# Narrower position logits and a moved attention finish in a fused attention and mixture-of-experts layer

### What is the reference?

```python
x = x + attn(layernorm(x))                  # 16 heads of 64, 4096 keys, model width 1024
#   content = q @ k.T / 8
#   offsets = clip(j - i, -128, 128) + 128   # 257 values
#   rp      = q @ Wr.T + br                  # 257 position logits for each query
#   pos     = rp[i, offsets[i, j]]
#   out     = softmax(content + pos) @ v
x = x + ffn(layernorm(x))                   # 2 shared experts, 16 routed, top 4, width 512
#   gate    = softmax(x @ router.T), kept for the top 4, else 0
#   ffn     = sum of down(gelu(up(x))) [* gate for the routed experts]
```

### What was edited?

The position-logit matmul makes the 257 different columns alone. VectorE copies them to columns 128 to 384 of the SBUF row, and fills the 128 columns in front and the 127 behind by copies that broadcast the first and the last of the 257 from PSUM; a drain stands before the signal. The finish of the last group is called after the eight gate products of the first routed expert (e == 2), no longer after the gate computation.

```diff
@@ def tensor_rp(E, g, r):
-        mm(E, PP[n % 2][:, :],
+        mm(E, PP[n % 2][:, 0:257],
            qaug[g % 2][r // 4][0:68, VB * 512 + j * 128:VB * 512 + (j + 1) * 128],
-           wraug[0:68, :], True, True).then_inc(t_rp, 1)
+           wraug[0:68, 128:385], True, True).then_inc(t_rp, 1)
@@ def vector_rp(E, g):
-            E.tensor_copy(rpsb[:, r * 512:(r + 1) * 512], PP[n % 2][:, :]).then_inc(v_rp, 1)
+            E.tensor_copy(rpsb[:, r * 512 + 128:r * 512 + 385], PP[n % 2][:, 0:257])
+            E.tensor_copy(rpsb[:, r * 512:r * 512 + 128],
+                          PP[n % 2][:, 0:1].to_broadcast([128, 128]))
+            E.tensor_copy(rpsb[:, r * 512 + 385:(r + 1) * 512],
+                          PP[n % 2][:, 256:257].to_broadcast([128, 127]))
+            E.drain().then_inc(v_rp, 1)
@@ def vector_program(E):
             if th == 0:
                 for k in range(7):
                     vector_route(E, 0, k)
-                vector_finish(E, NG - 1)
             for i in range(8, 16):
                 vector_down(E, th, 0, i)
@@
                 if th == 0 and e == NE - 1:
                     vector_gateT(E, 1)
+                if th == 0 and e == 2:
+                    vector_finish(E, NG - 1)
                 if e > 2:
                     for i in range(16):
                         vector_down(E, th, e - 1, i)
```

### Where does the old version spend its time?

The page is one execution under the profiler, slowest core; times in us unless marked ns, Lnnn a source line. Parts: engine busy times, 40 slices in busy tenths (PEclk is TensorE's granted clock), DMA queues, the critical chain, the costliest instruction groups (busy, mean ns, idle before and its releaser), DMA issues.

```text
span 2578.1 us, 36136 instructions; the slowest of 8 cores (2573.1 to 2578.1 us)
## 1 busy us (share of the span) xinstructions
PE 2435.1 (94%) x11631; PEld 1062.3 (41%) x11860; DVE 1414.1 (55%) x1899; ACT 1360.5 (53%) x1603; POOL 135.7 (5%) x142
## 2 busy tenths in 40 slices
PE   2999997999999999999999988999999999999999
PEld 0333442444444444444444433444444444444444
DVE  3555572455555444444445577566666545655656
ACT  2433432899999998999999971231311112111111
POOL 3000011000000000000000000000000000000000
PEclk8999997999999999999999999999999999999999
DMA  9332326634342434242423232644444467456454
GB/s 186 106 99 90 101 84 180 164 71 99 75 99 67 107 75 107 75 107 71 103 75 85 69 62 30 106 74 83 89 87 74 66 139 109 76 85 98 76 85 103
DMA packets 188343, 240.86 MB, mean 93 GB/s; under 512 B 9634, under 2 KB 142050, under 8 KB 186116
## 3 DMA queue, kind: packets, MB, share of 16 engines
q0 software_dynamic: 64784, 98.80, 23.4%
q1 hardware_dynamic: 123380, 139.74, 19.5%
HBM read 257.02 MB, written 63.50 MB: 124 GB/s over the span
## 4 chain that ended last, share of the span: by engine, by line
PE 85%; DVE 4%; DMA 4%; DVEq 3%; issue 2%; ACT 2%; SPq 0%; ACTq 0%; POOLq 0%
PE SP L421 50%; PE OB L421 14%; PE OA L421 12%; PE PP L421 9%; DMA big<-e_hbm 1%; DVE edgt L790 1%; DVEq L792 1%; ACT bfc L1131 1%; DMA f32s<-wdnT 1%; DVE big L900 1%; DMA big<-rp_hbm 1%; DMA rp_hbm<-f32s 0%; ACT f32c L1089 0%; DMA f32c<-brpad 0%; DVEq L837 0%
## 5 line engine op out<-in xcount | busy, mean ns | idle before, releaser
L1131 ACT ACTIVATE bfc<-SP 128x1024 bf16<-128x1024 f32 x1024 | 1006.1, 1023 | 94.9 <-PE SP L421 67.2
L421 PE MATMUL SP<-big 66*128 66x512 bf16 (+4 forms) x3000 | 786.2, 354 | 18.1 <-DVE x_own L909 7.6
L421 PE MATMUL SP<-big,f32s 128*128 128x512 bf16 x2822 | 634.9, 379 | 18.2 <-DVE x_own L909 5.4
L1089 ACT ACTIVATE f32c<-SP 128x512 f32<-128x512 f32 x256 | 152.5, 597 | 672.5 <-PE SP L421 653.7
L421 PEld LDWEIGHTS SP<-big,f32s 128*128 128x128 bf16 x2880 | 280.7, 98 | 357.6 <-issue 22.3
L421 PEld LDWEIGHTS SP<-big 66*128 66x128 bf16 (+1 forms) x3008 | 252.3, 97 | 415.9 <-issue 272.0
L421 PE MATMUL OB<-bfc,f32s 128*128 128x512 bf16 x1023 | 389.6, 381 | 12.8 <-DVE edgt L791 6.9
L421 PE MATMUL OA<-bfc,f32s 128*128 128x512 bf16 x921 | 352.2, 382 | 24.3 <-DVE edgt L790 15.8
L900 DVE TENSOR_TENSOR big<-f32c,bfc 128x512 bf16<-128x512 f32 x256 | 176.2, 692 | 263.2 <-ACT f32c L1089 249.9
L704 DVE CAST f32s<-PP 128x512 bf16<-128x512 f32 x256 | 177.0, 692 | 138.5 <-PE PP L421 135.9
L909 DVE TENSOR_TENSOR x_own<-x_own,SP 128x512 f32<-128x512 f32 x288 | 194.2, 686 | 72.2 <-PE SP L421 70.5
(11 more groups left out here) (143 smaller groups left out, 1683.9 us busy)
## 6 DMA issues: line engine op xcount, KB each, us to landing
f32s<-wupT POOLq DMA_DIRECT2D x36, 1024.0 KB, 14.9
rp_hbm<-f32s SPq DMA_DIRECT2D x32, 1024.0 KB, 5.2
big<-rp_hbm SPq DMA_DIRECT2D x32, 768.0 KB, 5.4
big<-wdnT POOLq DMA_DIRECT2D x18, 1024.0 KB, 10.0
f32s<-wdnT POOLq DMA_DIRECT2D x18, 1024.0 KB, 10.4
big<-q_hbm SPq DMA_DIRECT2D x64, 256.0 KB, 6.0
x_own<-xT SPq DMA_DIRECT2D x4, 2048.0 KB, 11.9
big<-xT SPq DMA_DIRECT2D x4, 2048.0 KB, 12.2
```

The source lines that it names most:

```text
L421: return E.matmul(dst, lhsT, rhs, start=start, stop=stop, skip_group_check=True)
L1089: E.activation(dst, UP[u % 2], AF.Gelu).then_inc(s_u, 1)
L1131: E.activation(pch[c % 4], SP[c % 2][:, :], AF.Exp).then_inc(s_exp, 1)
```

### How long did it take before?

| what | value |
|---|---|
| time, median of 3 runs | 2581.55 us (2581.52 to 2610.02) |
| profiled execution: its time, span | 2579.65 us, 2578.1 us |
| TensorE busy | 2435.1 us, 94% |
| VectorE busy | 1414.1 us, 55% |
| ScalarE busy | 1360.5 us, 53% |
| exponentials (line 1131), 1024 | 1006.1 us, idle before them 94.9 us |
| copies of position logits (line 704), 256 | 177.0 us, 692 ns each |
| position-logit matmuls, gates and others into PP, 753 in the trace | 179.3 us, 384 ns each |

### Faster or slower?

Run time went down by 1.3%.

The kernel became faster by 1.3%: the ratio to the kernel before is 0.9872, 95% interval 0.9826 to 0.9918. The times compared are 2550.41, 2552.97 and 2554.09 us, against 2581.52, 2581.55 and 2583.19 us before (the medians over all six, 2650.82 against 2596.15 us, hold runs in which the cores of one die were slower at a lower granted clock).

A forecast was written before the change was run, and what follows sets the result against it. The prediction took ScalarE to bound attention and the last finish to lie on the path that sets the end. It summed 2581.5 - 10 + 1.5 + 0.5 to about 2573.5 us, range 2568 to 2580.

The forecast's parts named there:

- ScalarE sets the pace, so fewer TensorE columns are worth nothing: In attention, ScalarE takes 1.01 us a step; 255 fewer TensorE columns, about 0.1 us a step, become idle time: gain 0.
- VectorE's longer copies: In attention, three copies replace one of 0.69 us, 0.9 to 1.05 us an item, fitting the step: loss 0 to 1 us.
- The moved finish: In the expert stage, removing TensorE's wait and slow matmuls gains about 10 us; the new place costs 1 to 2 us.
- the slow matmuls: In the gate stage, eight matmuls after TensorE's 7.17 us wait take 3.57 us, 1.89 before it; about 3 us falls away.
- The way to slower: In attention, reads and drain cost 1.5 us an item, TensorE waits 2.6 us in 31 groups: near 2653 us; over 2% slower: 0.03.

### Why was the prediction wrong on the size, and right on the finish?

The forecast was 2573.5 us with a range of 2568 to 2580; it took about 2553 us. The direction was right; about 21 us were missing in the sum.

**Attention: "ScalarE sets the pace, so fewer TensorE columns are worth nothing". This step failed.** The forecast read ScalarE's row "25 exponentials in 25.23 us" as work without a gap and took its mean, 1.01 us, as ScalarE's own pace. The row was a merged one and held two paces. In the eight steps of each group that also carry a position-logit matmul, TensorE ran five matmuls of 512 columns back to back, 1.08 us a step; ScalarE was busy there for only 8.25 of 8.68 us, and its exponentials started 1.08 us apart too. In most of the row's other steps they start 0.92 and 0.99 us apart in turn, 0.956 on the mean. A cut of 0.1 us in a step of 1.08 therefore counts in full: 8 x 0.1 = 0.8 us a group. Measured: 25.23 to 24.41 us, 0.82, in one group, and 21.8 us over 28 groups (936.9 to 915.1 us), 0.78 a group.

**Nor did ScalarE set the pace of those other steps.** An exponential has a duration of 1.02 us, but the next can start 0.92 us after it. What takes 0.956 us a step is a round between TensorE and ScalarE: the logits go to two PSUM tiles in turn, the matmuls that fill a tile start 0.14 us after the end of the exponential that empties it, take 0.59 us, and the next exponential from that tile starts 0.15 us later, 1.91 us for two steps. The change took TensorE's step to 0.98 us, just above this floor. That is read from the traces; no run changed the round by itself.

**TensorE's pace in the eight steps is the main cause, shown by four runs.** With the narrow matmul and its copies alone, these 28 groups of attention took 915.1 us and the ratio was 0.9916; with the finish alone they took 936.9; with the three copies but a matmul of 512 columns 936.9 too, ratio 1.0011. So it is the matmul's columns, neither the copies nor the finish. Cut further, to 16 columns, they took 909.7: a second cut of nearly the same size gave a quarter of the first, since the step then ends at the floor of 0.956 us.

The Trainium skill has the step's sum, in "TensorE: Matmul & The Clock Gate", section "Back-to-back issue gap", as the gap of one matmul by itself: N / 2.4 + 2.5 ns, thus 216 ns at 512 columns and, worked out from it as an estimate, 110 ns at 257. For a stream of weight loads and matmuls the same section gives about 131 ns at 512 columns. Five at 216 make 1.08 us, four and one at 257 make 0.97 us as an estimate; the traces, which are such streams, show 1.08 and 0.98, so the formula fits here, the 131 ns do not, and the measurement decides. "ScalarE: Activation LUTs", section "What ACT_TABLE_LOAD costs", says that back-to-back ACTIVATEs overlap by about 93 ns; the traces agree, with a duration of 1.02 us each and starts down to 0.92 us apart, an overlap of 0.10 us.

**VectorE's longer copies: right as far as the runs can tell.** Forecast were 0.9 to 1.05 us an item and at most a loss of 1 us. The copies took 429, 281 and 279 ns, and the items start 1.00 to 1.01 us apart. With the copies and the old matmul width attention took 936.9 us as before; the whole time was 1.0011 of the time before, with an interval (0.9999 to 1.0023) that just holds 1 and does not exclude a loss of some us.

**The moved finish: right in mechanism; the sum left out a term.** About 8.5 us net were forecast (10 gained, 1 to 2 given back). Alone it measured a ratio of 0.9967, 8.5 us with an interval of 5 to 12; that its middle meets the forecast is luck. From the shared experts' first down product to the routed experts' first, the traces show 4.9 us less with the finish moved alone and 6.6 less with the full change (83.4 us before, 78.5 and 76.8, means of the eight cores). The wait of 7.1 to 7.2 us is gone on every core, with the slow matmuls behind it. The forecast read these at 3 us on the core where they cost most; over the cores the 16 matmuls behind the wait took 5.1 to 6.5 us, where 16 take 3.61 at full clock: about 2 us more on the mean. A wait of 2.00 us stands behind the new place on every core, as forecast. What the forecast did not count is a low clock behind this short wait: 16 matmuls then took 5.3 to 5.5 us, against 3.61 at full clock, on 6 of 8 cores with the finish moved alone and on 3 of 8 with the full change.

**The way to slower did not come:** it wanted 1.5 us an item on VectorE, and an item took 1.0.

### What carries over to other kernels?

A merged row of one engine with no visible gap does not say that this engine sets the pace: its mean can hide waits shorter than the view shows, above all where its instructions overlap. Take the steps that differ (here eight of 32) by themselves, and compare the start-to-start distance of each engine's instructions with the least distance that they show anywhere. Busy time tells less: an engine that is idle for part of the stretch does not set the pace there (ScalarE, 8.25 of 8.68 us), but one that shows as busy throughout need not set it either (with 16 columns TensorE and ScalarE both show 7.65 of 7.65 us, and TensorE's matmuls wait in every step). What a cut is worth ends where the next limit begins, here a round between two engines, and a second cut in an experiment finds that point cheaply.

### What did the runs show of the hardware that was not expected?

An activation of 128x1024 from PSUM has a duration of 1.02 us, but the next can start 0.92 us after it (919 or 920 ns is the least distance on all 48 cores of the six traces), so durations added up overstate what ScalarE needs by about 11%. And a TensorE wait of 2 to 2.7 us was sometimes followed by a stretch at a low granted clock and sometimes not: behind the same wait of 2.00 us the matmuls were slow on 9 of 16 cores in the two traces with the moved finish. After the wait of 2.66 us in the trace of the full change the clock averaged 0.57 for 4 us, between the two levels of 1.2 and 2.4 GHz and near the lower one, and after the wait of 2.00 us, 15 us later on the same core, it was at the full level:

```profile
core 1: us, PE busy (x) PEld busy (x) DVE busy (x) ACT busy (x) POOL busy (x), PEclk, DMA share, GB/s
...
1594.00:1598.00 4.00, 4.00 (x11) 1.45 (x12) 2.12 (x4) 1.00 (x2) 0.00 (x0) 0.57 1.12 202
...
1611.60:1616.00 4.40, 4.39 (x21) 2.04 (x22) 2.88 (x5) 1.66 (x3) 0.00 (x0) 1.00 0.02 6
```

Eleven matmuls started in the 4 us at the low clock, 21 in the 4.40 us at the full one. Why one wait has that price and the other has not, no run here tells.
